# Attention block on 16 images: moments and group sums of the next image moved into the first two pairs of the scores

**Trace summary.** One profiled execution on the slowest core, in us unless ns is written; L12 is line 12 of the kernel. 1 busy time (PEld: TensorE's weight loads), 2 busy tenths in 40 slices (PEclk: granted clock), 3 DMA queues, 4 the chain that ended last, 5 costly groups with the idle time before them and its releaser, 6 DMA issues.

```text
span 2073.5 us, 26612 instructions
## 1 busy us (share of the span) xinstructions
PE 2048.0 (99%) x8906; PEld 1673.8 (81%) x8906; DVE 1573.8 (76%) x2790; ACT 774.5 (37%) x1161; POOL 20.3 (1%) x41
## 2 busy tenths in 40 slices
PE   8899999999999999999999999999999999999999
PEld 4778878888888888888888888888888888888887
DVE  7887786868869687786877868688796877968772
ACT  2433424334243343424434243342433434244340
POOL 0000000000000000000000000000000000000000
PEclk9999999999999999999999999999999999999999
DMA  3252433515334252332524335153341533325143
GB/s 122 87 166 73 139 105 103 155 66 169 115 91 132 70 177 99 112 110 92 176 76 135 105 105 157 66 164 120 88 134 66 174 106 111 111 92 177 36 133 112
DMA packets 173449, 239.99 MB, mean 116 GB/s; under 512 B 15664, under 2 KB 146736, under 8 KB 173360
## 3 DMA queue, kind: packets, MB, share of 16 engines
q1 hardware_dynamic: 171968, 236.00, 36.2%
q10 hardware_dynamic: 1392, 3.15, 0.4%
HBM read 138.42 MB, written 100.66 MB: 115 GB/s over the span
## 4 chain that ended last, share of the span: by engine, by line
PE 58%; DVE 17%; DMA 12%; SPq 5%; issue 3%; ACT 1%; DVEq 0%; ACTq 0%
PE ps L358 19%; PE ps L360 19%; PE ps L359 19%; DMA scratch<-blocks_out 12%; DVE blocks_out L856 7%; SPq L265 5%; DVE bn L678 3%; DVE tv_lo L867 2%; DVE up_lo L862 2%; DVE prob L849 1%; DVE ps L831 1%; DVE max_part L821 0%; ACT tv_hi L590 0%; DVE neg_shift L840 0%; DVE row_inv L847 0%
## 5 line engine op out<-in xcount | busy, mean ns | idle before, releaser
L358 PE MATMUL ps<-up_hi,tv_hi 128*128 128x512 f32 x1024 | 400.1, 391 | 7.2 <-DVE tv_lo L867 7.1
L359 PE MATMUL ps<-up_lo,tv_hi 128*128 128x512 f32 x1024 | 398.5, 389 | 0.0
L360 PE MATMUL ps<-up_hi,tv_lo 128*128 128x512 f32 x1024 | 398.5, 389 | 0.0
L358 PEld LDWEIGHTS ps<-up_hi,tv_hi 128*128 128x128 f32 x1024 | 192.2, 188 | 53.3 <-DVE tv_lo L867 13.6
L856 DVE STREAM_TRANSPOSE blocks_out<-prob 128x1024 f32<-128x1024 f32 x128 | 159.4, 1246 | 97.8 <-DMA scratch<-blocks_out 94.2
L360 PEld LDWEIGHTS ps<-up_hi,tv_lo 128*128 128x128 f32 x1024 | 192.2, 188 | 39.9
L359 PEld LDWEIGHTS ps<-up_lo,tv_hi 128*128 128x128 f32 x1024 | 192.2, 188 | 39.5
L586 ACT ACTIVATE up_hi<-blocks_in 128x1024 fp32r<-128x1024 f32 x128 | 135.5, 1059 | 219.6 <-DMA blocks_in<-scratch 219.5
L358 PE MATMUL ps<-x_hi,g_hi 128*128 128x512 f32 x512 | 200.0, 391 | 6.1 <-DVE x_lo L724 6.1
L358 PE MATMUL ps<-m_hi,x_hi 128*128 128x512 f32 x512 | 201.0, 393 | 0.8 <-ACT prob L579 0.6
L605 ACT ACTIVATE tv_hi<-x_in 128x512 fp32r<-128x512 f32 x120 | 75.3, 633 | 335.9 <-PE ps L360 200.6
(11 more groups left out here) (117 smaller groups left out, 3115.5 us busy)
## 6 DMA issues: line engine op xcount, KB each, us to landing
scratch<-blocks_out SPq DMA_DIRECT2D x512, 128.0 KB, 2.9
blocks_in<-scratch SPq DMA_DIRECT2D x128, 512.0 KB, 3.3
x_in<-x SPq DMA_DIRECT2D x62, 512.0 KB, 5.4
res<-x SPq DMA_DIRECT2D x64, 256.0 KB, 3.8
blocks_in<-x SPq DMA_DIRECT2D x64, 256.0 KB, 3.8
out<-res SPq DMA_DIRECT2D x64, 256.0 KB, 2.7
out<-blocks_in SPq DMA_DIRECT2D x64, 256.0 KB, 2.9
w_k<-wk ACTq DMA_DIRECT2D x4, 256.0 KB, 5.2
```

The source lines that it names most:

```text
L358: nc.tensor.matmul(acc, left_hi, right_hi, start=start, stop=False, skip_group_check=adds)
L359: nc.tensor.matmul(acc, left_hi, right_lo, start=False, stop=False, skip_group_check=adds)
L360: return nc.tensor.matmul(acc, left_lo, right_hi, start=False, stop=stop, skip_group_check=adds)
```

**Timings so far.**

| What | us |
|---|---|
| median of 3 runs (2074.28 to 2075.99) | 2074.81 |
| the profiled execution: its time, its span | 2075.33, 2073.5 |
| TensorE (PE) busy | 2048.0 (99%) |
| VectorE (DVE) busy | 1573.8 (76%) |
| ScalarE (ACT) busy | 774.5 (37%) |
| PE waiting for DVE's `x_lo` (L724) and `up_lo` (L770), one wait each | 6.1, 5.8 |
| group sums of the image at 1060 to 1190 us: first instruction starts, last one ends | 1151.53, 1154.40 |
| DVE idle ahead of e22, e11, e12, e21 of the same image's pairs 0 and 1 | 1.20, 1.37, 0.41, 1.73 |
| granted TensorE clock, mean (share of full speed) | 0.997 |

**Task.**

```python
def _L0_conv_ref(x, gn_gamma, gn_beta, wq, bq, wk, bk, wv, bv, wp, bp):   # x: (16, 512, 32, 32) f32
    ...
    residual = x
    xn = group_norm(x, gn_gamma, gn_beta)        # 32 groups of 16 channels, per image
    q = conv1x1(xn, wq, bq).reshape(B, C, H * W)
    k = conv1x1(xn, wk, bk).reshape(B, C, H * W)
    v = conv1x1(xn, wv, bv).reshape(B, C, H * W)
    scale = C ** (-0.5)
    energy = jnp.einsum('bci,bcj->bij', q, k) * scale
    attn = jax.nn.softmax(energy, axis=-1)
    out = jnp.einsum('bij,bcj->bci', attn, v).reshape(B, C, H, W)
    out = conv1x1(out, wp, bp)
    return out + residual
```

**Patch.** For images 1 to 14, the four `moments` calls for the next image move from between the splits of V to after `e11` of pair 0 and of pair 1, and `group_stats` moves from before the first output chunk to the end of pair 1. Image 0 keeps the old place. Only VectorE's program changes.

```diff
                 e11(b, 0)
+                early = has_next and not at_start(b)
+                if early:
+                    moments(b + 1, 0)
+                    moments(b + 1, 1)
                 for p in range(1, PAIRS):
                     e22(b, p - 1)
                     e11(b, p)
+                    if p == 1 and early:
+                        moments(b + 1, 2)
+                        moments(b + 1, 3)
                     if p >= 2:
                         transpose_blocks(b, 2 * p - 3)
                     e12(b, p - 1)
...
                     if p >= 2:
                         split_pt(b, 2 * p - 4)
                     inverse(b, 2 * p - 1)
+                    if p == 1 and early:
+                        group_stats(b + 1)
                 e22(b, PAIRS - 1)
...
                 split_v(b, 3)
-                if has_next:
+                if at_start(b):
                     moments(b + 1, 0)
                 split_pt(b, 5)
                 split_v(b, 4)
-                if has_next:
+                if at_start(b):
                     moments(b + 1, 1)
                 split_v(b, 5)
                 split_pt(b, 6)
-                if has_next:
+                if at_start(b):
                     moments(b + 1, 2)
                 split_v(b, 6)
-                if has_next:
+                if at_start(b):
                     moments(b + 1, 3)
                 split_v(b, 7)
                 split_pt(b, 7)
-                if has_next:
+                if at_start(b):
                     group_stats(b + 1)
                 result(b, 0, 0)
```

**Forecast.** The prediction took TensorE, 99% busy, as the bound. A loss of about 2 us per image less 0.6 regained, net 1.4 us times 14 images, gave +20 us: 2094 us, range 2079 to 2103.

**Outcome.** New time over old: 1.0048, so close to no change.

The changed kernel takes 2084.61 us (median of 6 runs, 2083.28 to 2086.67) against 2074.98 us before on the same chip: ratio 1.0048, 95% interval 1.0035 to 1.0061, 9.6 us slower. The direction was forecast; the forecast of 2094 us was some 19 us over the time before, twice what was measured.

A forecast was written before the change was run, and what follows sets the result against it.

The forecast's parts named there:

- e11: VectorE step in the scores; the 0.69 us wait ahead of the next one was to take up part of the delay.
- The gain at the tail: TensorE's wait for the low halves of V goes: about 0.5 to 0.6 us per image, some 8 us over 14 images.
- VectorE 3.5 us late at the end of pair 1: Moved work of 7.6 us enters two pairs with about 4 us of usable idle, so VectorE leaves pair 1 some 3.5 us late.
- e22: VectorE step in the scores; a TensorE product waits for that of pair 1, where part of the 2 us loss was forecast.
- The transpose of tile 1 about 2.1 us late: After pair 1, VectorE's waits take up 1.4 us of the delay, so this transpose starts about 2.1 us late.
- the two idle times that the trace names: VectorE's waits of 0.69 us ahead of the next e11 and 0.71 us ahead of tile 1's transpose take up 1.4 us.
- It can't be caught up: Each later transpose waits for the previous spill through the one shared buffer, so exponent 4 is about 2 us late too.
- The slack at the first V product: Exponent 4 ends at 1118.81, the first V product begins at about 1119.1: next to no slack.
- the size of the loss: TensorE loses about 2 us per image, in part already at the product that waits for e22 of pair 1.
- The named way to the other side: Spills land sooner when starting later, the pairs' slack swallows the delay, kernel ends at 2067 us; chance of faster 0.10.
- a single gate for the exponent: VectorE's row maximum for the pair stands in order behind the spill-bound transpose, making exponent 4 about 2 us late.

**Why the prediction was right in direction and twice too large.**

The main cause of the 9.6 us: the group sums, 2.9 us of short instructions one behind another at the end of pair 1 of the scores, have too little idle time of VectorE behind them. They delay the transpose of score tile 1 by 1.56 us, past the landing of tile 0's spill (its transfer to DRAM out of the one buffer that all transposes share). From there the transposes go at the pace of the spills, and the exponent of tile 4, which the first V product waits for, came late: that wait rose from 0.23 to 1.29 us per image. With the sums put back and the moments left early, the kernel took 2070.1 us, 5.8 us less than the kernel before; with the sums alone moved early it took 2083.8 us, 7.9 us more. The kernel before, measured beside these two, took 2075.9 us. Whether other work of 2.9 us in that place would do the same, or the sums in another early place less, was not run.

Point by point:

- The gain at the tail, forecast as 0.5 to 0.6 us per image: right. The wait for the low halves of V ahead of the first output group fell from 0.69 to 0.02 us per image, 9 us in 14 images. The moments alone bring it: with only the sums moved, 0.63 us stayed.
- VectorE 3.5 us late at the end of pair 1: nearly right. e22 of pair 1, VectorE's next step on the scores, started 3.22 us later.
- The transpose of tile 1 about 2.1 us late: too large, it was 1.56. Half of the difference is the 3.22 in place of 3.5. The other half: the prediction took off the two idle times that the trace names ahead of the next e11 and of the transpose, 1.4 us, but the intervals between the starts of e22, e11 and the transpose shrank by 0.82 and 0.84 us, 1.66 together. Rows that follow without a wait overlap a little (in the changed kernel e11 starts at 1108.32 us while the row before it runs until 1108.46), and the idle times of the trace do not count that.
- "It can't be caught up": wrong as put. The next transpose was only 0.96 us late, for the interval from the end of tile 1's transpose to the start of tile 2's was 3.63 us instead of 4.23. With it went an earlier fetch (the transfer that reads a tile back from DRAM): that of tile 0 had been issued 2.46 us ahead of the end of tile 1's transpose instead of 1.25. With the sums alone moved early both came again (3.63 and 2.44 us); that the overlap of the two transfers is the reason was not tested. The transpose after that was 1.48 late again, as its interval was 4.77 us instead of 4.25. After that the delay stayed at 1.5 us to the end of the scores.
- The slack at the first V product, forecast as next to none: right, it was already waited for in the kernel before (0.23 us). So the 1.48 us arrive as 1.06 more there and 0.39 us at p4 of pair 1, the product that waits for e22: 1.45 us in all where 2 were forecast.

The step that failed is thus the size of the loss, 2 us where 1.45 were measured, and in it the claim that the delay of a transpose is carried on whole. Against a gain of 0.67 us, a little over the 0.6 forecast, that left 0.79 us net per image instead of 1.4, and 14 images make 11 instead of 20 us.

That as much as 1.45 us was left is partly luck. The interval of 4.77 us is a mean of 9 images at 4.80 to 5.13 us and 5 at 4.24 to 4.44; nothing in the prediction foresaw the long ones. In the 5 images without it TensorE waited 1.24 us in all, 0.33 more than before; in the 9 others 1.95 us. So the lengthened interval goes with 9 times 0.71, 6.4 of the 11 us. Without it the change would have cost about 14 times 0.33, or 4.6 us (an estimate from the 5 images): still slower, but a quarter of the forecast. What lengthens the interval stays open. The named way to the other side, spills that land sooner when they start later, was real for one interval (0.6 us), and the long interval gave most of it back.

The prediction also named a single gate for the exponent, VectorE's row maximum in order behind a transpose. That was half of it. With this row maximum put ahead of the transpose, the wait at V vanished and 1.01 us came up at p3 of the last pair, through ScalarE's copy behind a fetch; the kernel took 2081.4 us. With that second gate moved too, it took 2069.5 us with all the work still in the first two pairs, while the kernel before in the same order took 2073.4 us. So the amount of VectorE's work alone did not make the loss: most of it (1.06 of 1.45 us) came from the late chain of spills together with work that stood in order behind it. The 0.39 us at p4 of pair 1 is VectorE's lateness itself, and stayed at 0.40 us in the new order.

TensorE's share of busy time says nothing of this: 99% before and 98% after. The Trainium skill, page "Perfetto Trace Analysis", section "Identifying the Most-Contended Engine", warns that matmul busy time is a poor measure of the distance to the roofline and prefers the kernel's share of peak FLOP/s and the share of weight loads; here the latter went from 81% to 80%, no plainer. The interval between matmul starts showed it.

**What to carry to other kernels.**

Before moving work into an engine's idle time, ask what stands in order behind it: in this kernel idle time ahead of a matmul's result took up most of the moved work (0.36 us of the moments' 4.7 were left at the next transpose), but a delay ahead of a step that feeds a chain of transfers through one buffer went on, in changing size, to what was queued behind that chain. Move the pieces singly; here the larger piece (4.7 us) alone gained 5.8 us and the smaller one (2.9 us) alone lost 7.9 us. Look at the images one by one before taking a mean for one effect. When a wait is taken away, look for the next instruction in order that waits on the same source before counting the gain, on every engine that reads from it.

**What the runs showed of the hardware that was not expected.**

One 8 KB packet of the instruction queue falls late into the scores of each of images 1 to 14, and its place follows VectorE's program: 63.7 to 64.4 us from the image's first matmul before, 53.1 to 54.0 us in the changed kernel, while the spill of tile 2 is under way. There the transpose of tile 3 starts 1.46 to 1.61 us after that packet in each of the 14 images: where the packet began at 53.58 us or later (9 images) the transpose started 4.80 to 5.13 us after the one before had ended, where it began at 53.34 or earlier (5 images) 4.24 to 4.44. In the kernel before this interval was 4.14 to 4.36 us. With the sums put back the packet stands at 63.8 to 64.4 us, and the interval ahead of tile 5's transpose is longer where it is later, if loosely (4.32 us at 63.78, 4.54 at 64.23, 5.17 at 64.40).

Other runs speak against a simple rule. With the sums alone moved early the packet stands at 53.4 to 54.1 us as well, yet the interval ahead of tile 3's transpose was 4.22 to 4.59 us in 13 images and 5.28 in one, and the transpose started 0.14 to 1.37 us after the packet. In the kernel before, with the packet at 63.7 to 64.4 us, the interval ahead of tile 5's transpose was 4.21 to 4.61. Whether the packet delays the spill or both wait for a third thing was not tried.

The Trainium skill, page "DMA: Bandwidth & Descriptors", section "Queues, rings and completion order", says that each DMA engine takes its queues in turn, packet by packet, and gives row 14 to the runtime's refills. The queue's name in the trace (q14, instruction) agrees. By the turn alone the packet, recorded with 0.309 us in most images, would hold a spill up by about as much (an estimate from that row and the page's rule); the up to 0.9 us seen here are more, and no run explains them.
